# An audio tower block on Trainium2: a new opening, own orders of the first and last turns, and the expert rank from two operations

## The edit

- Opening: x of every group is transposed in tiles of 64 rows, one clip at a time, so that the unused rows of `xin` need no clearing; there are three `xin` buffers. Groups 0 to 2 are loaded ahead, ahead of most weights, group 3 once group 0 is transposed. The bias, gain and shift of the first layernorm come in as one row each and are spread over the partitions by a matmul with ones. For group 0, h is also centred ahead of its inverse standard deviation (`y_u`), so that s needs no row sum of h. Fewer `keep_clock` matmuls stand ahead of turn 0, and some more within turns 0 to 2.
- Turns 0 to 2 are written out in an order of their own, as are turn 7 and what follows it. At the end the router of group 7 goes ahead of its h1 products, and its gate is made beside group 6's last layer; h1 and h2 of group 7 and the router use other banks.
- Expert rank: "beats" is `other > own * below`, with `below` 1 - 2^-24 for experts earlier in order and 1 for later ones, in place of `is_gt`, `is_ge`, a multiplication and a maximum. The probabilities are made from exponentials of at least 2^-123.
- Bank use: y goes to the bank `tb` instead of `om[0]`; each pair of experts' weighted tile is released separately, and `gate_t` once the bias matmuls have read it.

```diff
+        xin = [sb(f"xin{b}", [128, GP, BLK]) for b in range(3)]
...
 
-        def pairs_of(bank, width):
-            return bank.rearrange("p (a c) -> p a c", a=GP)[:, :, 0:width]
+        def x_banks(k):
+            return ZB if 2 <= k <= 4 else RING
+        def x_sides(k):
+            return banks[:, x_banks(k):x_banks(k) + 2, :].rearrange("p s (a c) -> p s a c", a=GP)[:, :, :, 0:NBLK]
+        x_t_sides = x_t[:, :, 0:128].rearrange("p a (s c) -> p s a c", s=2)[:, :, :, 0:NBLK]
 
         def clips_of(bank, clips):
             return bank[:, 0:64 * clips].rearrange("p (c u) -> p c u", u=64)[:, :, 0:T]
...
         h2_weighted = [sem(f"h2_weighted{e}") for e in range(EP)]
+        weighted_read = [sem(f"weighted_read{e}") for e in range(EP - 1)]
...
         def _(sp):
-            def load_rows(tile, side, rows, group, done):
-                sp.dma_start(tile[64 * side + rows.start:64 * side + rows.stop, :, :],
-                             x_blocks[side][rows, group * GP:(group + 1) * GP, :]).then_inc(done, 16)
+            def load_rows(side, rows, group):
+                sp.dma_start(xin[group % 3][64 * side + rows.start:64 * side + rows.stop, :, :],
+                             x_blocks[side][rows, group * GP:(group + 1) * GP, :]).then_inc(x_loaded[group % 3], 16)
 
             def load_blocks(group):
-                for side in range(2):
-                    for rows in (slice(0, XTOP), slice(XTOP, NBLK)):
-                        load_rows(xin, side, rows, group, x_loaded)
-            load_rows(xin_first, 0, slice(0, XTOP), 0, x_first)
-            load_rows(xin_first, 1, slice(0, XTOP), 0, x_first)
-            sp.wait_ge(xin_cleared, 2)
+                for rows in (slice(0, XTOP), slice(XTOP, NBLK)):
+                    for side in range(2):
+                        load_rows(side, rows, group)
+            load_rows(0, slice(0, XTOP), 0)
+            load_rows(1, slice(0, XTOP), 0)
+            load_rows(0, slice(XTOP, NBLK), 0)
             load_blocks(1)
             for half in range(2):
                 sp.dma_start(q_w[64 * half:64 * half + D, :, :].rearrange("i p (s j) -> i (p s) j", s=2),
                              attn_q.rearrange("h i j -> i h j")).then_inc(q_loaded, 16)
+            load_blocks(2)
+            sp.dma_start(e_raw[:].rearrange("i (h j) -> i h j", h=HEADS),
+                         attn_e.rearrange("h i j -> i h j")).then_inc(e_loaded, 16)
+            sp.dma_start(rb2_sb[:], router_b2.partition_broadcast(128)).then_inc(rb2_loaded, 16)
             sp.wait_ge(weights_cleared, 3)
...
             for g in TURNS:
-                if has_tokens(g + 1):
-                    sp.wait_ge(x_in_psum, g + 4)
-                    load_blocks(g + 4)
+                if g and has_tokens(g):
...
         def _(pool):
             eng = nc.gpsimd
             eng.memset(ident[:], 0.0).then_inc(pool_step, 1)
-            pool.wait_ge(pool_step, 1)
+            eng.memset(ones_row[:], 1.0).then_inc(pool_step, 1)
+            pool.wait_ge(pool_step, 2)
             eng.affine_select(out=ident[:], in_=ident[:], compare_op=ALU.not_equal, fill=1.0, base=0,
...
                 done.then_inc(pool_step if part == 0 else spread_made, 1)
+            rstd(st1, y_var, y_rstd, 1)
             rstd(st2, h_var, h_rstd, 1)
-            pool.wait_ge(rows_loaded, 64)
+            pool.wait_ge(s_ready, 1)
             scale_y(1)
             normalise_y(1)
-            for tile in (h2w, rh, gate_parts):
-                eng.memset(tile[:], 0.0).then_inc(cleared, 1)
-            for g in TURNS:
+            normalise_s(1)
+            scale_y(2)
+            normalise_y(2)
+            rstd(st3, a_var, a_rstd, 1)
+            for g in (1, 2):
+                normalise_s(g + 1)
+                scale_y(g + 2)
+                normalise_y(g + 2)
+                rstd(st3, a_var, a_rstd, g + 1)
...
             act.dma_start(tokw_raw[:], tok_w).then_inc(tokw_loaded, 16)
-            act.wait_ge(xin_cleared, 1)
-            load_first(0)
-            load_first(1)
...
             def gate_t_copy(k):
                 act.wait_ge(gt_in_psum, k + 1)
                 if k:
-                    act.wait_ge(o_in_psum, k)
-                eng.copy(gate_t[:, :, 0:ROWS + 1], zb[0][0:64, 0:256].rearrange("p (k c) -> p k c", k=2)[:, :, 0:ROWS + 1]
+                    act.wait_ge(biases_in_psum, k)
...
+            act.wait_ge(rows_in_psum, 1)
+            eng.copy(rows_sb[:], zb[0][:, 0:3 * D].rearrange("p (r d) -> p r d", r=3)).then_inc(rows_copied, 1)
             y_square(0)
             x_copy(1)
             h_square(0)
+            y_square(1)
             s_wrap(0)
-            y_square(1)
             s_feat_copy(0)
             x_copy(2)
 
-            for g in TURNS:
+            qs_copy(0, 0)
+            qs_copy(0, 1)
+            h_square(1)
+            y_square(2)
+            z_copy(0, 0)
+            z_copy(0, 1)
+            s_wrap(1)
+            z_copy(0, 2)
+            z_copy(0, 3)
+            s_feat_copy(1)
+            x_copy(3)
+            a_square(0)
...
                     l_exp(k)
 
+            qs_copy(G - 1, 0)
+            qs_copy(G - 1, 1)
+            h_feat_copy(G - 2)
+            h1_relu(G - 2, 0)
+            h1_relu(G - 2, 2)
+            rh_relu(G - 2)
+            probs_exp(G - 3)
+            z_copy(G - 1, 0)
+            z_copy(G - 1, 1)
+            l_exp(G - 2)
+            h1_relu(G - 2, 1)
+            h2_relu(G - 2, 0)
+            h2_relu(G - 2, 1)
+            probs_exp(G - 2)
+            z_copy(G - 1, 2)
+            z_copy(G - 1, 3)
+            h2_relu(G - 2, 2)
+            gate_t_copy(G - 3)
+            a_square(G - 1)
+            gate_t_copy(G - 2)
+            h_feat_copy(G - 1)
+            rh_relu(G - 1)
+            l_exp(G - 1)
+            h1_relu(G - 1, 0)
+            h1_relu(G - 1, 2)
+            probs_exp(G - 1)
+            h2_relu(G - 1, 0)
+            h1_relu(G - 1, 1)
+            h2_relu(G - 1, 2)
+            gate_t_copy(G - 1)
...
 
             def add_logits(k):
                 dve.wait_ge(l_in_psum, k + 1)
-                eng.tensor_tensor(logits[0:ROWS], l_ps[0:ROWS], row(rb2_sb[0:ROWS, :], EXPERTS),
+                l_ps = ROUTER_BANKS[k][1][0:ROWS, 0:GP * EXPERTS].rearrange("p (a e) -> p a e", a=GP)
+                eng.tensor_tensor(logits[0:ROWS], l_ps, row(rb2_sb[0:ROWS, :], EXPERTS),
                                   ALU.add).then_inc(l_added, 1)
                 dve.wait_ge(l_added, k + 1)
                 eng.tensor_reduce(rst[0:ROWS, 0, :], logits[0:ROWS], axis=AX.X, op=ALU.max).then_inc(l_max, 1)
@@ -662,21 +789,18 @@
                 dve.wait_ge(ex_summed, k + 1)
                 eng.reciprocal(rst[0:ROWS, 2, :], rst[0:ROWS, 1, :]).then_inc(ex_inv, 1)
                 dve.wait_ge(ex_inv, k + 1)
-                eng.tensor_tensor(probs[0:ROWS], ex[0:ROWS], wide(rst[0:ROWS, 2, :], EXPERTS),
-                                  ALU.mult).then_inc(probs_made, 1)
+                eng.scalar_tensor_tensor(probs[0:ROWS], ex[0:ROWS], TINY, wide(rst[0:ROWS, 2, :], EXPERTS),
+                                         ALU.max, ALU.mult).then_inc(probs_made, 1)
 
             def compare(k):
                 dve.wait_ge(probs_made, k + 1)
-                eng.tensor_tensor(above[0:ROWS], other, own, ALU.is_gt).then_inc(above_made, 1)
-                eng.tensor_tensor(tied[0:ROWS], other, own, ALU.is_ge).then_inc(tied_made, 1)
+                eng.tensor_tensor(bar[0:ROWS], own, below[0:ROWS].unsqueeze(1).to_broadcast(shape),
+                                  ALU.mult).then_inc(bar_made, 1)
 
             def pick(k):
-                dve.wait_ge(tied_made, k + 1)
-                eng.tensor_tensor(tied_e[0:ROWS], tied[0:ROWS],
-                                  earlier[0:ROWS].unsqueeze(1).to_broadcast(shape), ALU.mult).then_inc(tied_cut, 1)
-                dve.wait_ge(above_made, k + 1)
-                dve.wait_ge(tied_cut, k + 1)
-                eng.tensor_tensor(beats[0:ROWS], above[0:ROWS], tied_e[0:ROWS], ALU.max).then_inc(beats_made, 1)
+                dve.wait_ge(bar_made, k + 1)
+                eng.tensor_tensor(beats[0:ROWS], other, bar[0:ROWS], ALU.is_gt).then_inc(beats_made, 1)
                 dve.wait_ge(beats_made, k + 1)
                 eng.tensor_reduce(rank[0:ROWS], beats[0:ROWS], axis=AX.X, op=ALU.add).then_inc(rank_made, 1)
                 dve.wait_ge(rank_made, k + 1)
...
                 dve.wait_ge(gate_in_psum[e], k + 1)
-                if e == 0 and k:
+                if k == 0:
+                    dve.wait_ge(cleared, 7)
+                elif e == EP - 1:
                     dve.wait_ge(o_in_psum, k)
-                elif e == 0:
-                    dve.wait_ge(cleared, 7)
+                else:
+                    dve.wait_ge(weighted_read[e], k)
                 eng.tensor_tensor(h2w[:, 2 * e:2 * e + 2, :, 0:T].rearrange("p e c t -> p (e c) t"),
...
             dve.wait_ge(y_added, 1)
```

(296 more changed lines are left out.)

324 lines of the change are left out of this document (212 added, 112 removed).

## The computation

```python
patches = x[:, idx, :].reshape(B, 45, 256)         # windows of 16 steps, stride 8
y = einsum('bpi,di->bpd', patches, W) + b          # D = 64
h = layernorm(y) * gamma + beta
s = layernorm(h)
qs = einsum('bti,hij->bhtj', s, Q)                 # 8 heads
Omega = einsum('bhtj,buj->bhtu', qs, s) * tril
h = h + einsum('bhtu,bhui->bti', Omega, einsum('hij,buj->bhui', E, s))
f = layernorm(h)
p = softmax(relu(f @ router_w1 + b1) @ router_w2 + b2)   # 6 experts
top_w, top_i = top_k(p, 2); routing = softmax(top_w)
expert_out = relu(relu(f @ w1 + b1) @ w2 + b2) @ w3 + b3
out = h + sum of the two picked experts' outputs, weighted by routing
```

## Baseline

| what | before |
|---|---|
| median time, 3 runs | 170.98 us (170.39 to 175.57) |
| profiled execution: its own time, and its span | 170.67 us, 168.7 us |
| busy share PE, DVE, ACT, POOL | 76%, 61%, 44%, 29% |
| mean granted TensorE clock | 0.957 |

### One profiled run, no edit

How to read it: one execution, slowest core, us unless ns; L and a number is a source line. 1 busy time by engine, 2 the same in 40 slices (tenths; PEclk the granted TensorE clock), 3 DMA queues, 4 the chain that set the end, 5 groups by cost and what they waited for, 6 DMA issues and landing times.

```text
span 168.7 us, 7006 instructions
## 1 busy us (share of the span) xinstructions
PE 128.3 (76%) x2958; PEld 108.3 (64%) x2958; DVE 102.8 (61%) x312; ACT 73.5 (44%) x208; POOL 49.4 (29%) x72
## 2 busy tenths in 40 slices
PE   1752059576879579999999899989989997868291
PEld 0541059465658466986897798778868865738191
DVE  5456500634852766787498769749875864846531
ACT  0310102243565459437636835673585275181000
POOL 4035660032723433171244317034430200200000
PEclk9999999999999999999999999999999999997555
DMA  2393221001000200011021000100000000010101
GB/s 61 76 136 48 42 48 30 0 4 35 14 2 4 47 4 4 22 27 26 6 48 28 1 4 4 28 4 4 22 4 4 7 21 4 4 26 4 22 0 26
DMA packets 12654, 3.78 MB, mean 22 GB/s; under 512 B 9616, under 2 KB 12624, under 8 KB 12624
## 3 DMA queue, kind: packets, MB, share of 16 engines
q1 hardware_dynamic: 11300, 2.98, 9.1%
q10 hardware_dynamic: 1324, 0.36, 0.9%
HBM read 2.60 MB, written 0.74 MB: 20 GB/s over the span
## 4 chain that ended last, share of the span: by engine, by line
PE 46%; DVE 16%; ACT 13%; issue 10%; SPq 10%; POOL 3%; DMA 1%; DVEq 0%; ACTq 0%; POOLq 0%
PE banks L906 7%; PE banks L1053 7%; ACT h L483 6%; PE banks L937 6%; PE banks L888 5%; PE banks L924 4%; PE banks L856 4%; ACT z_t L437 4%; DVE h2w L715 3%; PE banks L1027 3%; DVE omega L619 3%; PE banks L817 2%; POOL st L318 2%; SPq L241 2%; DVE st L558 2%
## 5 line engine op out<-in xcount | busy, mean ns | idle before, releaser
L318 POOL TENSOR_TENSOR st<-st,minus_half 109x4 f32<-109x4 f32 x24 | 24.1, 1011 | 77.2 <-DVE st L558 77.2
L619 DVE TENSOR_TENSOR omega<-banks,causal 109x360 f32<-109x360 f32 x32 | 15.5, 527 | 7.7 <-PE banks L906 7.7
L937 PE MATMUL banks<-e_t,z_t 128*64 128x65 f32 (+1 forms) x512 | 18.2, 221 | 0.0
L906 PE MATMUL banks<-qs,s_feat 64*64 64x180 f32 (+1 forms) x256 | 13.4, 322 | 6.2 <-DVE omega L619 4.4
L1053 PE MATMUL banks<-w_w,h2w 64*64 64x64 f32 (+1 forms) x768 | 17.6, 242 | 0.6 <-DVE h2w L715 0.2
L937 PEld LDWEIGHTS banks<-e_t,z_t 128*64 128x64 f32 (+1 forms) x512 | 16.6, 129 | 0.3 <-issue 0.3
L1053 PEld LDWEIGHTS banks<-w_w,h2w 64*64 64x64 f32 (+1 forms) x768 | 15.5, 144 | 1.9 <-DVE h2w L715 1.4
L483 ACT ACTIVATE h<-banks,b_sb 128x180 f32<-128x180 f32 x48 | 16.7, 444 | 0.0
L437 ACT COPY z_t<-banks 128x360 f32<-128x360 f32 x32 | 13.5, 484 | 7.0 <-PE banks L924 7.0
L466 ACT ACTIVATE h<-banks,b_sb 128x360 f32<-128x360 f32 x24 | 11.7, 558 | 7.5 <-PE banks L979 7.5
L906 PEld LDWEIGHTS banks<-qs,s_feat 64*45 64x45 f32 (+1 forms) x256 | 8.4, 124 | 10.0 <-DVE omega L619 6.7
(11 more groups left out here) (109 smaller groups left out, 230.9 us busy)
## 6 DMA issues: line engine op xcount, KB each, us to landing
xin<-in_x_dram SPq DMA_DIRECT2D x14, 64.0 KB
out_dram<-hbuf SPq DMA_DIRECT2D x16, 45.0 KB, 1.7
w_w<-in_L_ffn_expert_w_dram SPq DMA_DIRECT2D x5, 96.0 KB
xin<-in_x_dram SPq DMA_DIRECT2D x14, 28.0 KB
q_w<-in_L_attn_Q_dram SPq DMA_DIRECT2D x2, 128.0 KB, 5.8
xin_first<-in_x_dram SPq DMA_DIRECT2D x2, 64.0 KB
e_raw<-in_L_attn_E_dram ACTq DMA_DIRECT2D x1, 128.0 KB, 5.3
b_raw<-in_L_ffn_expert_b_dram SPq DMA_DIRECT2D x8, 1.5 KB
```

What stands on the lines that cost most here:

```text
L318: eng.tensor_tensor(st[0:ROWS, 1, :], st[0:ROWS, 0, :], minus_half[0:ROWS, :], ALU.pow).then_inc(done, 1)
L619: eng.tensor_tensor(omega[0:ROWS, u, par].rearrange("p k h t -> p (k h t)"), om[par][0:ROWS, 0:N], causal[0:ROWS, :], ALU.mult).then_inc(o ...
L906: done = mm(om[par][clip_rows(side), NH * j:NH * (j + 1)], s_feat[top(par), slot, 0:WIDTH[side]], qs[top(par), 2 * p + side, :, :].rearran ...
L937: done = mm(yb[clip_rows(side), (D + 1) * p:(D + 1) * (p + 1)], z_t[:, i, :, :].rearrange("p c t -> p (c t)")[:, first:first + WIDTH[side] ...
```

## Forecast, written ahead of the run

TensorE was taken to bound the steady turns, with the change acting mostly at the two ends. Opening 11 + turns 0 to 2 4 + steady turns 0.3 + end 3.5 = 18.8 us off 170.98 gave 152.2, forecast 152.5, range 146 to 160.

## On the chip

The kernel now needs 14.0% less time.

The changed kernel takes 147.34 us in the median of six runs (146.90 to 147.55); the kernel before took 173.61 us in the median of its six runs beside it. The ratio is 0.860, with a 95% interval of 0.854 to 0.865: 14% faster. The new kernel's six executions have a mean granted clock of 0.997 to 1.0.

The account below looks back on a forecast made before the run.

Parts of the forecast that it names:

- The opening: Ahead of the first query product: early x loads, fewer fillers and a shorter chain to s gain 11 us.
- The second part: Opening, group 0: bias and gain as rows put y near 8.5; parallel centring cuts about 2 us; s near 15.
- way to no gain: Opening: early loads share DMA queues, group 0 waits, clock falls to 1.2 GHz; about 170 us; within 2%: 0.04.
- Turns 0 to 2: First turns, held by VectorE and GpSimd chains: turn 0 shrinks 3 to 5 us, turn 1 1 to 2; 4 us.
- The step that failed: Turns 0 to 2: little TensorE work yet nearly full cost, so starting the next group's sums early gains 4 us.
- Turns 3 to 6: Steady turns, bounded by TensorE: they gain little, 0.3 us in all.
- The end: Group 7: gate made before group 6's last layer saves about 3 us, held clock up to 1.5; taken as 3.5.
- a held clock: At the end: the spread takes 1.58 us at the lower clock, 0.91 earlier; holding it gains up to 1.5 us.

## Review

### Why the prediction was right in its direction and low in its sum

The forecast was 152.5 us, with a range of 146 to 160; it measured 147.34. The main cause of the gain is that much of TensorE's waiting was taken out at the two ends: in the opening (13.1 us of the 23.0 by which the span got shorter) and from turn 7 on (8.4 us, some of it by the clock). In the opening TensorE was busy for 13.0 of 29.1 us and is now for 12.8 of 16.0; at the end it was for 26.6 of 37.0, and is for 24.3 of 28.6. Turns 1 to 6, with most of the work, took 89.6 us before and 90.3 after, and turn 0 gave 2.1.

**The opening: forecast 11 us, measured 13.1.** Each step came somewhat earlier than forecast: y of group 0 was added at 8.05 us (forecast near 8.5), s began at 14.04 (near 15), and the first query product at 15.97 (near 17). The step had two parts. The first, that the first query product waits not for its own operand but for the load of x two groups on, was right. In the kernel before, s of group 0 ended at 19.54 us and the product started at 29.10; moving that one load ahead of the weights, and nothing else, started it at 21.23, 7.9 us earlier. Only 3.4 us of the 9.6 between were TensorE waiting for that load with s at hand; 4.7 more were the twenty-four filler matmuls (their results are read by nobody) that stood behind it in TensorE's order, and sixteen of these ran ahead of s once the load came early. The second part, a shorter chain to s (5.1 us of the 13.1), is read from the two traces and was not run alone. In the old trace the chain was also held by work that doesn't belong to it: y's deviation was ready at 12.31, but VectorE, in its fixed order, first waited for the transposed E and copied it, and began to normalise at 14.17. The add into h and the scaling to s took 1.01 and 0.95 us beside GpSimd work, where in the new kernel, with GpSimd idle, each takes 0.42. Not every such pair costs: the multiplication at 14.17 took 0.42 beside the same GpSimd instructions. The rows of the old kernel:

```profile
13.34 2.01 POOL L356 TENSOR_SCALAR_AFFINE_SELECT spread_raw<-spread_raw 64x768 f32<-64x768 f32 x2
13.83 0.42 DVE L732 COPY e_t<-banks 128x256 f32<-128x256 f32 x1 [2.09 <-PE banks L1072]
14.17 0.42 DVE L736 TENSOR_TENSOR y_n<-y_g,st 109x256 f32<-109x256 f32 x1
14.62 1.01 DVE L738 TENSOR_TENSOR hbuf<-y_n,beta_sb 109x256 f32<-109x256 f32 x1
```

The forecast's way to no gain began with x, query and expert loads sharing the DMA queues so that group 0 waits for them. That did not happen: x of group 0 was transposed from 4.42 us on (4.52 before), and the new opening's trace shows no wait of TensorE for a load (without the early fillers, 0.4 us for x of group 0).

**Turns 0 to 2: forecast 4 us, measured 2.2.** Turn 0 gave 2.1, turn 1 0.8, and turn 2 cost 0.7. The step that failed was to read the idle share of TensorE in the first turns as time that a new order gives back. Turn 1 has 2.8 us without a matmul in 14.4 (11.62 busy), and the chain that ended last still runs in part over VectorE (the residual add and centring, 2.3 us) and ScalarE (qs, h1 and h2 taken out of PSUM, 4.2 us). GpSimd, which the forecast named too, is not on it. Turn 2 has 2.0 us without one in 16.0, and VectorE busy 12.9 us of it, which was 11.3 of 15.4 before; no run shows which of these made it longer. Turn 0's gain needs the clock: without the twenty-one fillers of the opening and turns 0 to 2, turn 0 took 12.89 us, as long as the old one (12.95), since its query product and y product ran at half rate (2.68 and 1.96 us in place of 1.46 and 1.15). The clock was named in the forecast as part of the way in which all could be lost; it turned out to be worth about 2 us ahead of turn 3, not 18.

**Turns 3 to 6: forecast 0.3 us, measured -0.7.** The new kernel's trace shows 1.5 us there in which TensorE stood ahead of its products of z and e, waiting for nothing that the profile shows; the old one shows none. In the new kernel without its early fillers this wait was absent and the turns took 58.25 us; in the ones without its last fillers, with the old rank and with the old order at the end it was 1.0, 0.7 and 0.8 us, and they took 59.4, 59.5 and 58.8. So the time goes roughly with this wait, and the wait's cause stays open. The two operations less in the expert rank gave nothing: with four operations again the kernel took 147.29 us.

**The end: forecast 3.5 us, measured 8.4.** This is the term that was mis-sized, and most of the 5.2 us by which the forecast was too high. With the old order put back behind turn 6, and all else new, the kernel took 154.88 us, and the stretch from turn 7's first query product was 37.1 us again. The forecast counted only that group 7's gate waits for group 6's last layer (3 us), and a held clock (1.5). Two things were missed.

First, the order has a longer wait in it, further ahead. The old kernel at its end:

```profile
146.54 0.41 PE L948 MATMUL banks<-ident,a_n 109*128 109x109 f32 x2
...
150.87 0.38 PE L956 MATMUL banks<-h_feat,rw_diag 128*64 128x90 f32 x4 [0.87 <-ACT h L483]
...
153.26 1.41 DVE L715 TENSOR_TENSOR h2w<-banks,h 128x360 f32<-128x360 f32 x3 [0.63 <-PE banks L1027]
...
154.59 0.17 DVE L558 TENSOR_REDUCE rst<-ex 109x4 f32<-109x24 f32 x1
...
156.90 0.30 DVE L675 TENSOR_TENSOR tied_e<-tied,earlier 109x144 f32<-109x144 f32 x1
...
159.06 0.21 DVE L706 TENSOR_TENSOR gate_parts<-gate,gate_parts 109x48 f32<-109x48 f32 x1
...
162.47 2.82 PE L1053 MATMUL banks<-w_w,h2w 64*64 64x64 f32 x96
```

and the new one:

```profile
131.81 0.41 PE L1193 MATMUL banks<-ident,a_n 109*128 109x109 f32 x2
...
132.62 0.38 PE L1207 MATMUL banks<-h_feat,rw_diag 128*64 128x90 f32 x4
...
137.85 0.21 DVE L830 TENSOR_TENSOR gate_parts<-gate,gate_parts 109x48 f32<-109x48 f32 x1
...
140.90 1.61 PE L1319 MATMUL banks<-w_w,h2w 64*64 64x64 f32 x96
```

Up to the transposes of group 7's normalised features both take the same (14.9 us from the first query product, and 14.7). From there the router starts after 4.3 us in the old order, behind h1 and h2, and after 0.8 in the new one; the gate is ready after 12.7 us, and after 6.3. That is 6.5 us, 3.5 ahead of the router and 3.0 between router and gate, and 1.8 more come behind the gate (9.4 us to the end, and 7.6). The 3.0 are as large as what the forecast gave to the wait for group 6's last layer, but partly by luck: it took the layer's length for the wait. The old kernel's VectorE had the comparisons of the rank ready at 155.76, and the wait and the add held it until 156.90, 1.1 us, and only 0.3 in the old order with the clock held. Another 1.7 us went ahead of that, as the sum of the exponentials, ready at 152.89, stood behind group 6's weighing in VectorE's order and began at 154.59.

Second, the clock was worth more than 1.5; a part of the times just given is the clock's. With fillers in the gaps of the old order the granted clock stayed at 2.4 GHz from turn 7 on and the stretch was 33.8 us, 3.3 less than 37.0, because both last layers (2.61 and 2.82 us, nearly all of it at 1.2 GHz, and 1.61 at 2.4) and the work between them shrink, not the spread alone. The fillers themselves cost little there: from turn 7's first query product to group 6's last layer it took 22.2 us with and without them. At equal clock the new order without fillers takes 28.0, 5.7 us less. These two are the whole: 3.3 and 5.7, less 0.6 for the new order's fillers, which it doesn't need (without them the kernel took 146.08 us at full clock).

The Trainium skill, "TensorE: Matmul & The Clock Gate", section "Part 1: The HAM clock gate", says that "the default state is throttled, and activity releases the throttle". The traces agree: in the old kernel's opening the x transposes of a group took 0.96 to 0.99 us and in turn 0 0.59, and from 154.2 us on the granted clock was 0.5, after TensorE had been busy for 1.28 of the 3 us between 150 and 153; the denser end kept 2.4 GHz with no filler at all.

### What to carry to other kernels

At the two ends of a pipeline of groups, follow the last group's longest chain from its first operation and ask at each step what stands ahead of it in the engine's fixed order: here the router behind the expert layers cost 3.5 us, and the wait for group 6's last layer, which stood out in the trace, 1.1. A load that is issued behind bulk weights can hold work two stages ahead of its use, and one line moved is enough to see it. Take fillers out one stretch at a time afterwards: here those ahead of turn 0 and in it were worth 2 us in that turn (taken out together with those of turns 1 and 2, they made 0.7 us of the whole time), turns 1 and 2 took as long without theirs, and those of the end cost 0.6 us.

### What the runs showed of the hardware

- The record of the granted clock doesn't show the start. In the new kernel PEclk is 1.00 from 0 to 16 us, but the thirty-two matmuls of a y product take 1.97 us at 5.95 and 1.95 at 9.38, and 1.15 at 17.35. The change came between the two, where twelve filler matmuls stood ahead of s: the s transposes at 14.54 took 0.58 us, and 0.98 in the kernel without the early fillers, where TensorE had stood idle for 3.2 us ahead of them. So durations of equal groups tell the clock where the record doesn't. The Trainium skill, "TensorE: Matmul & The Clock Gate", section "Seeing it yourself", warns that the clock's trace events were seen to be unreliable, which agrees with these durations.
- A VectorE operation of two SBUF operands over 109 x 256 elements took 0.42 us with GpSimd idle, 0.95 and 0.99 beside a GpSimd operation on two tiles of the same size (0.72 and 0.73 us), and 1.01 once beside its `affine_select`. It took 0.42 beside GpSimd's `pow` on 109 x 4 elements, and one such operation also beside the `affine_select`, so it depends on what GpSimd does. The Trainium skill, "GPSIMD Engine Reference", section "1. Specifications", says that GpSimd's SBUF interfaces are shared with VectorE, with contention for instructions of two SBUF inputs; the longer times agree, and the two kinds of 0.42 us show that it doesn't strike each time.
- The clock of the old kernel fell at 154.2 us with no long wait ahead of it: between 150 and 153 us TensorE's longest gap was 0.87 us, followed by two of 0.43.
